# Expert 0 in high and low parts of the rounded type, its weights split during the gated attention

**Profile.** The page is one execution under the profiler, slowest core; times in us unless marked ns, Lnnn a source line. Parts: engine busy times, 40 slices in busy tenths (PEclk is TensorE's granted clock), DMA queues, the critical chain, the costliest instruction groups (busy, mean ns, idle before and its releaser), DMA issues.

```text
span 383.1 us, 8928 instructions; the slowest of 8 cores (378.2 to 383.1 us)
## 1 busy us (share of the span) xinstructions
PE 359.2 (94%) x3416; PEld 316.6 (83%) x3416; DVE 268.7 (70%) x695; ACT 226.8 (59%) x560; POOL 79.3 (21%) x129
## 2 busy tenths in 40 slices
PE   1999898999979999999998999999999999999997
PEld 0899567987769887699876887788889999999996
DVE  5736895767857678775878766557625879998871
ACT  3632686527785367863575746664844697666560
POOL 3350266202480222812124010100000000000000
PEclk9988999999999999999999999999999999999999
DMA  6947696431643305524059033600603966654000
GB/s 185 322 180 261 253 270 227 166 122 65 193 175 131 130 3 197 233 87 173 3 219 373 8 105 118 226 3 0 217 8 116 317 220 217 219 193 148 1 3 27
DMA packets 25818, 58.54 MB, mean 153 GB/s; under 512 B 4144, under 2 KB 16560, under 8 KB 25648
## 3 DMA queue, kind: packets, MB, share of 16 engines
q1 hardware_dynamic: 25072, 57.57, 43.6%
q10 hardware_dynamic: 704, 0.40, 0.4%
HBM read 38.01 MB, written 0.26 MB: 100 GB/s over the span
## 4 chain that ended last, share of the span: by engine, by line
PE 75%; SPq 7%; DMA 7%; DVE 4%; issue 3%; ACT 2%; POOL 0%; ACTq 0%; DVEq 0%; POOLq 0%
PE bank L364 17%; PE bank L1450 10%; PE bank L1411 10%; PE bank L415 8%; DMA stack<-KT_low 6%; SPq L266 6%; PE bank L435 5%; PE bank L908 5%; PE bank L973 4%; PE bank L401 3%; PE bank L389 2%; PE bank L1393 2%; PE bank L935 2%; SPq L255 2%; PE bank L1433 2%
## 5 line engine op out<-in xcount | busy, mean ns | idle before, releaser
L666 DVE CUSTOM_DVE_ANT_0 probs<-bank,bias 128x400 f32<-128x400 f32 (+2 forms) x128 | 70.8, 570 | 28.5 <-PE bank L401 27.1
L572 ACT ACTIVATE probs<-probs,neg_max 128x802 f32<-128x802 f32 x64 | 61.7, 965 | 23.4 <-DVE neg_max L671 23.3
L415 PE MATMUL bank<-ident,probs 128*128 128x128 f32 (+1 forms) x416 | 65.8, 280 | 2.5 <-ACT probs L572 2.5
L415 PEld LDWEIGHTS bank<-ident,probs 128*128 128x128 f32 (+1 forms) x416 | 46.7, 140 | 14.3 <-issue 7.7
L401 PE MATMUL bank<-stack,QS 128*128 128x400 f32 (+1 forms) x128 | 45.3, 389 | 4.0 <-DVE top L666 3.3
L540 ACT COPY PT<-bank 128x512 f32<-128x512 f32 x64 | 33.6, 525 | 23.5 <-PE bank L415 22.9
L435 PE MATMUL bank<-PT,V 128*32 128x128 f32 (+1 forms) x832 | 37.8, 280 | 2.5 <-ACT PT L540 2.5
L540 DVE COPY PT<-bank 128x512 f32<-128x512 f32 x48 | 32.9, 686 | 7.0 <-PE bank L415 6.9
L324 POOL TENSOR_TENSOR QS<-queries,pairmask 128x128 fp32r<-128x128 f32 x32 | 14.4, 472 | 108.6 <-PE bank L401 107.9
L435 PEld LDWEIGHTS bank<-PT,V 128*32 128x32 f32 (+1 forms) x832 | 20.3, 108 | 17.3 <-issue 12.3
L1491 ACT ACTIVATE h_raw<-bank,b 128x256 f32<-128x256 f32 x56 | 25.3, 541 | 15.4 <-PE bank L1411 15.4
(11 more groups left out here) (150 smaller groups left out, 856.7 us busy)
## 6 DMA issues: line engine op xcount, KB each, us to landing
raw_w<-in_w SPq DMA_DIRECT2D x16, 1024.0 KB, 7.0
stack<-KT_high SPq DMA_DIRECT2D x64, 200.2 KB, 2.4
stack<-KT_low SPq DMA_DIRECT2D x32, 200.2 KB, 2.4
bias<-in_bias SPq DMA_DIRECT2D x8, 800.5 KB, 10.8
raw_c<-in_ctxT SPq DMA_DIRECT2D x8, 401.0 KB, 6.4
raw_c<-in_ctxT SPq DMA_DIRECT2D x8, 400.0 KB, 7.6
a_wo<-in_a_wo SPq DMA_DIRECT2D x1, 2048.0 KB, 10.5
a_wq<-in_a_wq SPq DMA_DIRECT2D x1, 1536.0 KB, 8.9
```

The lines of the kernel that those rows point to most:

```text
L415: last = nc.tensor.transpose(turn_bank[r][0:n, (t % 2) * D + i * P:(t % 2) * D + (i + 1) * P], probs[a % 2][:, i, t * P:t * P + n], ident[ ...
L572: nc.scalar.activation(probs[r][:, i, at:to], probs[r][:, i, at:to], ACT.Exp, bias=neg_max[r][:, i:i + 1], accum_out=total[r][:, i, half:h ...
L666: nc.vector.tensor_tensor_reduce(probs[r][:, i, at:at + n], score_bank[m % 2][:, 0:n], bias[:, 2 * a + i, at:at + n], 1.0, LOWEST, ALU.add ...
```

**Timings so far.**

| what | value |
|---|---|
| time, median of 3 runs | 382.93 us (382.88 to 384.11) |
| the profiled execution | 384.87 us; span of the slowest core 383.1 us |
| TensorE matmul busy | 359.2 us, 94% of the span |
| VectorE busy | 268.7 us, 70% |
| ScalarE busy | 226.8 us, 59% |
| one low part of a weight (128x2048) on VectorE, L1310 | 2.29 us |
| one high part of a weight (128x2048) on ScalarE / VectorE, L1467 | 1.93 / 1.22 us |
| the two high parts of one turned tile on ScalarE, L1347 | 0.46 us |
| the two low parts of one turned tile on VectorE, L1353 | 0.49 us |

**Reference program.**

```python
logits = flat_x @ W_router + b_router
top_vals, top_idx = jax.lax.top_k(logits, TOP_K)           # TOP_K = 2 of 8
...
router_weights = jax.nn.softmax(sparse_logits, axis=-1)
for e in range(NUM_EXPERTS):
    expert_mask = jnp.any(top_idx == e, axis=-1)
    h = jax.nn.relu(flat_x @ W1[e] + b1[e])                # 256 -> 1024
    y = h @ W2[e] + b2[e]                                  # 1024 -> 256
    w = router_weights[:, e] * expert_mask.astype(x.dtype)
    final_output = final_output + y * w[:, None]
```

**Change tried.** Expert 0 is computed as the others are: its weights are split into high and low parts, its two products take the three rounded matmuls each, and its hidden values are kept as high and low parts in buffer 0 of `hT`. ScalarE makes the high parts of its weights at steps 2 and 3 of the gated attention, VectorE the low parts at steps 3 and 5. The first product still goes tile by tile, now with `three` on 128 columns of `allT`. The loads of the raw weights of expert 2 onward come in plain order, each as soon as the low part two experts back was taken. The float32 path of expert 0 is gone.

```diff
--- before.py
+++ after.py
@@ -80,6 +80,7 @@
 FILL_AFTER = {1: [0, 1], 2: [2, 3, 4], 3: [5, 6]}
 PROJECTED = max(FILL_AFTER) + 1
 
+FIRST_HIGH_AT, FIRST_LOW_AT = {2: 0, 3: 1}, {3: 0, 5: 1}
 FIRST_SUMS_AT, FIRST_NORM_AT, TURN_FIRST_AT, KEEP_FIRST_AT = KV + 2, KV + 3, KV + 4, KV + 5
 SUM_STEPS = 2
 LN = 3
@@ -1241,7 +1242,6 @@
     xn, xnT = sb(beside, "f_xn", [P, NT, D]), sb(beside, "f_xnT", [P, KC, TOK])
     allT = pair(beside, "allT", [P, KC, TOK])
     h_raw = [sb(rest, f"h_raw{r}", [P, 2, TOK]) for r in range(RAW_H)]
-    h_whole = sb(Region(rest.at, rest.end), "h_whole", [P, FC, TOK])
     hT = [pair(rest, f"hT{r}", [P, FC, TOK]) for r in range(2)]
     up_bank, down_bank, turn_bank, route_bank = bank[0:4], bank[4:6], bank[4:6], bank[6]
 
@@ -1271,10 +1271,8 @@
     def sync(sp):
         def load_weights(e, n):
 
-            if e == 2:
-                sp.wait_ge(*((down_filled, NT) if n else (up_filled, UPB)))
-            elif e > 2:
-                sp.wait_ge(w_low[n], e - 2)
+            if e >= 2:
+                sp.wait_ge(w_low[n], e - 1)
             sp.dma_start(raws[n][e % 2][:, :, :], dram[names[n]][e].rearrange("(k p) f -> p k f", p=P)).then_inc(raw_loaded[n][e % 2], 16)
 
 
@@ -1289,14 +1287,12 @@
         sp.wait_ge(*gated["first_tile"])
         for n in range(2):
             load_weights(1, n)
+        load_weights(2, 0)
 
         sp.wait_ge(*gated["added"])
         sp.dma_start(b2[:, :, :], dram["b2"]).then_inc(b2_loaded, 16)
-        load_weights(2, 0)
-        load_weights(3, 0)
-        load_weights(3, 1)
         load_weights(2, 1)
-        for e in range(4, NE):
+        for e in range(3, NE):
             for n in range(2):
                 load_weights(e, n)
         for j in range(NT):
@@ -1306,7 +1302,7 @@
 
     def weights_low(eng, engine, e, n):
         w = ws[n][e % 2]
-        eng.wait_ge(w_high[n], e)
+        eng.wait_ge(w_high[n], e + 1)
         engine.tensor_tensor(w[1][:, :, :], raws[n][e % 2][:, :, :], w[0][:, :, :].bitcast(F32), ALU.subtract).then_inc(w_low[n], 1)
 
     def norm_sums(dve, j):
@@ -1358,6 +1354,8 @@
             turn_normed(pe, 0)
 
     def meanwhile_scalar(act, n):
+        if n in FIRST_HIGH_AT:
+            weights_high(act, nc.scalar.copy, 0, FIRST_HIGH_AT[n])
         if n == KEEP_FIRST_AT:
             keep_whole(act, 0)
             keep_high(act, 0)
@@ -1368,6 +1366,8 @@
             norm_sums(dve, 0)
         if n == FIRST_NORM_AT:
             norm(dve, 0)
+        if n in FIRST_LOW_AT:
+            weights_low(dve, nc.vector, 0, FIRST_LOW_AT[n])
         if n == KEEP_FIRST_AT:
             keep_low(dve, 0)
 
@@ -1385,37 +1385,23 @@
         last.then_inc(r_filled, 1)
 
     def tensor(pe):
-        def up_whole(j, q):
-
-            for half in range(2):
-                f, at = 2 * q + half, half * TOK + j * P
-                for k in range(KC):
-                    last = nc.tensor.matmul(up_bank[q][:, at:at + P], raw_w1[0][:, k, f * P:(f + 1) * P], of_tile(xnT, j, k),
-                                            start=(k == 0), stop=(k == KC - 1))
-            return last
-
-
-        route(pe, 0)
-        pe.wait_ge(raw_loaded[0][0], 16)
-        for q in range(UPB):
-            up_whole(0, q)
-        turn_normed(pe, 1)
-        pe.wait_ge(xT_kept, KC * NT)
-        for q in range(UPB):
-            up_whole(1, q).then_inc(up_filled, 1)
-        route(pe, 1)
-
         def three(to, left, right, n_k):
             todo = [(k, x, y) for k in range(n_k) for x, y in ((0, 0), (0, 1), (1, 0))]
             for i, (k, x, y) in enumerate(todo):
                 last = nc.tensor.matmul(to, left(k, x), right(k, y), start=(i == 0), stop=(i == len(todo) - 1))
             return last
 
+        def first_up(j, q):
+
+            for half in range(2):
+                f, at = 2 * q + half, half * TOK + j * P
+                last = three(up_bank[q][:, at:at + P], lambda k, x: w1[0][x][:, k, f * P:(f + 1) * P],
+                             lambda k, y: of_tile(allT[y], j, k), KC)
+            return last
+
         def up(e):
             r = e % 2
-            if e == 1:
-                pe.wait_ge(all_kept, KC * NT)
-            pe.wait_ge(w_low[0], e)
+            pe.wait_ge(w_low[0], e + 1)
             for q in range(UPB):
                 pe.wait_ge(up_read, UPB * (e - 1) + q + 1)
                 for half in range(2):
@@ -1424,59 +1410,48 @@
                                  lambda k, y: allT[y][:, k, :], KC)
                 last.then_inc(up_filled, 1)
 
-        def down_whole():
-
-            pe.wait_ge(raw_loaded[1][0], 16)
-            pe.wait_ge(up_read, UPB)
-            for j in range(NT):
-                for f in range(FC):
-                    last = nc.tensor.matmul(down_to(0, j), h_whole[:, f, j * P:(j + 1) * P], raw_w2[0][:, f, :],
-                                            start=(f == 0), stop=(f == FC - 1))
-                last.then_inc(down_filled, 1)
-
         def down(e):
             r = e % 2
-            pe.wait_ge(w_low[1], e)
+            pe.wait_ge(w_low[1], e + 1)
             if e < NE - 1:
-                pe.wait_ge(h_kept, UPB * e)
+                pe.wait_ge(h_kept, UPB * (e + 1))
             if e >= 2:
                 pe.wait_ge(added, share_place(e - 2, NT - 1) + 1)
             for j in range(NT):
                 for f in range(FC):
                     if e == NE - 1 and j == 0 and f % 2 == 0:
 
-                        pe.wait_ge(h_kept, UPB * (e - 1) + f // 2 + 1)
+                        pe.wait_ge(h_kept, UPB * e + f // 2 + 1)
                     for i, (x, y) in enumerate(((0, 0), (0, 1), (1, 0))):
                         last = nc.tensor.matmul(down_to(e, j), hT[r][x][:, f, j * P:(j + 1) * P], w2[r][y][:, f, :],
                                                 start=(f == 0 and i == 0), stop=(f == FC - 1 and i == 2))
                 last.then_inc(down_filled, 1)
 
+        route(pe, 0)
+        pe.wait_ge(w_low[0], 1)
+        pe.wait_ge(all_kept, KC)
+        for q in range(UPB):
+            first_up(0, q)
+        turn_normed(pe, 1)
+        pe.wait_ge(all_kept, KC * NT)
+        for q in range(UPB):
+            first_up(1, q).then_inc(up_filled, 1)
+        route(pe, 1)
         for e in range(1, NE):
             up(e)
-            if e == 1:
-                down_whole()
-            else:
-                down(e - 1)
+            down(e - 1)
         down(NE - 1)
 
     def weights_high(eng, copy, e, n):
 
         eng.wait_ge(raw_loaded[n][e % 2], 16 * (e // 2 + 1))
-        if e > 2:
+        if e >= 2:
             eng.wait_ge(*((down_filled, NT * (e - 1)) if n else (up_filled, UPB * (e - 1))))
         copy(ws[n][e % 2][0][:, :, :], raws[n][e % 2][:, :, :]).then_inc(w_high[n], 1)
 
     def scalar(act):
         keep_whole(act, 1)
         keep_high(act, 1)
-
-        def relu_whole():
-            for q in range(UPB):
-                act.wait_ge(up_filled, q + 1)
-                for half in range(2):
-                    last = nc.scalar.activation(h_whole[:, 2 * q + half, :], up_bank[q][:, half * TOK:(half + 1) * TOK], ACT.Relu,
-                                                bias=b1[:, 0, 2 * q + half:2 * q + half + 1])
-                last.then_inc(up_read, 1)
 
         def relu(e):
             r = e % 2
@@ -1484,8 +1459,8 @@
                 act.wait_ge(down_filled, NT * (e - 1))
             for q in range(UPB):
                 act.wait_ge(up_filled, UPB * e + q + 1)
-                if e >= 2:
-                    act.wait_ge(h_kept, UPB * (e - 2) + q + 1)
+                if e:
+                    act.wait_ge(h_kept, UPB * (e - 1) + q + 1)
                 for to in (h_raw[q][:, :, :], hT[r][0][:, 2 * q:2 * q + 2, :]):
                     for half in range(2):
                         last = nc.scalar.activation(to[:, half, :], up_bank[q][:, half * TOK:(half + 1) * TOK], ACT.Relu,
@@ -1493,7 +1468,7 @@
                 last.then_inc(up_read, 1)
 
         act.wait_ge(loaded, 64)
-        relu_whole()
+        relu(0)
         act.wait_ge(r_step, 2 * NT + 2)
         nc.scalar.activation(logit[:, :, :], logit[:, :, :], ACT.Exp).then_inc(r_exp, 1)
         weights_high(act, nc.scalar.copy, 2, 0)
@@ -1564,6 +1539,7 @@
                 to_x(share_place(e, j), j, down_to(e, j), e)
 
         weights_low(dve, nc.vector, 1, 0)
+        h_low(0)
         shares(dve)
         dve.wait_ge(b2_loaded, 16)
         add_b2(0)
```

**Outcome.** Run time went up by 3.2%.

| what | before | after |
|---|---|---|
| median on the same chip | 383.52 us | 395.37 us (395.12 to 396.27, 4 runs) |
| ratio | 1 | 1.0316, 95% interval 1.0277 to 1.0355 |
| span of the profiled core | 383.1 us | 393.5 us |
| TensorE busy | 359.2 us | 367.3 us |

A forecast was written before the change was run, and what follows sets the result against it. The prediction took TensorE to set the time where the change acts, so its added work and waits are paid in full: -1.15 + 3.7 + 0.8 + 2.5 = +5.9 us, giving 388.8 us, range 384.6 to 393.5.

The forecast's parts named there:

- First term: Expert 0's two products on TensorE: first product 3.7 us longer over two tiles, second product 1.15 us shorter.
- Second term: Second tile's first product of expert 0 also waits for its input's rounded and low parts: about 0.8 us more.
- Third term: Gated attention: VectorE's subtractions delay the last scaling, so TensorE waits 2 to 2.6 us.
- VectorE's chain to expert 2's first weight: Low part of that weight ready about 312.6 us, wanted about 313: adds nothing, but would swallow most of a gain.
- The rival upwards: Rounded matmuls lose their speed at 128 columns and take some 215 ns; time near 398 us.
- The rival to the other side: 128-column matmuls take half of 120 ns, the subtraction falls into a gap: TensorE's sum -2.1 us, 380.9 us.

**Why the prediction was wrong.**

The forecast was slower, 388.8 us with a range up to 393.5; 395.37 us was measured. The direction and most terms held; the step that failed is that TensorE's clock was taken as full throughout, and what was summed had no term for it. A fall to half the clock cost about 7 of the 11.9 us.

**Main cause.** In the slowest profiled core the granted clock dropped from 1.00 to 0.50 (2.4 to 1.2 GHz) about 0.4 us into the second tile's first product of expert 0 and came back more than 13 us later. The same 48 matmuls took 5.41 us for the first tile and 10.20 us for the second. With what stands behind them at the low clock it is 6.6 of the 10.4 us by which the spans differ. What the engine did before: 5.4 us of rounded matmuls that pass 128 columns in 113 ns, where those of 256 columns take 118 to 120 ns, then a pause of 1.35 us, then the same matmuls again. At this place it took both. With ten 256-column matmuls put into the pause the clock stayed at 1.00 in all eight cores and the kernel took 1.0124 times the time of the kernel before, against 1.0294 on the same chip with the pause open and one subtraction moved, and 1.0316 for the change as it is. With expert 0's first product back in float32, the pause left as long and one load moved in the queue, the clock held there in every core and the kernel took 387.45 us against 395.28 us for the changed kernel on the same chip; 3.3 us of that is the shorter product itself. A longer pause needs no such matmuls: with both tiles taken at once in 256 columns TensorE paused nearly 4 us, and the clock fell in all eight cores. The Trainium skill, TensorE: Matmul & The Clock Gate, Part 1: The HAM clock gate, says that the gate follows how busy TensorE has been recently; the trace agrees in that the clock went after a stretch of matmuls that pass half the columns in about the same time, and returned under the dense 256-column matmuls, but the profile's busy share alone does not show it, since TensorE counts as 100% busy in the 128-column stretch.

**First term, expert 0's own matmuls: +2.55 us forecast (+3.7 and -1.15).** At the full clock it was right: the first tile went from 3.67 to 5.41 us, +1.74 against +1.85 forecast, and the second product from 6.91 to 5.66 us, -1.25 against -1.15. The second tile's at the full clock is +1.6 (3.84 to 5.41), so the term is +2.1 in all. The reason given, that the load of 128 weight columns bounds a 128-column matmul, fits: loads still take 192 ns from begin to end, and the matmuls start every 113 ns. The Trainium skill, TensorE: Matmul & The Clock Gate, LDWEIGHTS (loading the stationary operand), gives columns / 1.2 ns, 107 ns for 128 columns as an estimate from the page; the trace's 113 ns stands just above it.

**Second term, the longer pause before the second tile: +0.8 us.** It was +0.72 us (0.63 to 1.35). Its price was right and its meaning missed: the pause is one of the two things that pulled the clock down.

**Third term, the two subtractions in the gated attention, the second ahead of the last scaling: +2 to 2.6 us.** It was +2.0 us: from the start of the last large projection to the router's product TensorE took 25.1 us against 23.1 before, in all eight cores. The place was right and the size stands at the low end of the range; the sum used 2.5. With the second subtraction moved behind the scaling the stretch took 23.7 us, so 1.4 us of the 2.0 were that one's and 0.6 the first one's; the clock fell all the same.

**VectorE's chain to expert 2's first weight.** It was put a few tenths of a microsecond before TensorE's need, so that it adds nothing, and said to swallow most of a gain. At the full clock TensorE waited 0.45 us for it, so the first half missed by under 1 us; once the float32 product made TensorE earlier it waited 1.85 us, as the second half said.

**The rival upwards.** The forecast named 215 ns for a rounded matmul of 128 columns as a form that loses its speed, and near 398 us. The second tile's matmuls did take 212 ns, but the first tile's, of the same form, took 113 ns: it was the clock, not the form. The rival to the other side, matmuls of half the length and no wait in the gated attention, did not come (its terms add up to -1.9 us, not to -2.1).

The terms at the full clock add up to 1.74 + 1.6 + 0.72 + 2.0 - 1.25 = 4.8 us, 5.3 with VectorE's wait. The kernel with the filled pause, at a ratio of 1.0124 (1.0102 to 1.0145), would be 4.8 us (3.9 to 5.6) above 383.5. That is what the forecast's sum of 5.9 us should be held against; the other 7 us of the 11.9 are the clock.

Left open: why two cores of the profiled execution, with the same instructions and the same 1.35 us pause, kept the full clock; no run varied the start of the stretch alone. Open too is what in the rounded 128-column matmuls counts: the float32 product that held the clock differs from them in form and is also shorter, 3.67 us a tile against 5.41, and no run changed one without the other.

**What to carry to other kernels.**

Matmuls that load 128 weight columns for 128 moving columns count as busy in the profile but do half the work in their time; before moving to a form that needs more of them, look for a wait of TensorE in their midst, and read the granted clock of each core, not only the mean. If the wait can't go, other matmuls in it may be cheaper than the idle time, or one product of full width behind the whole wait (ratio 1.0106 here, against 1.0124 with the pause filled). Read a delay from the starts of the same instructions before and after: the profile listed 1.4 us of idle time where TensorE was 2.0 us later. A part placed on an idle engine "during" another stage is paid for where it stands in that engine's order: behind the last piece of work that the critical engine waits for, the subtraction cost TensorE 1.4 us less in that stretch. That the kernel's time fell with it is not shown.

**What the runs showed of the hardware.**

- Rounded matmuls of 128x128 weights start every 113 ns with 128 columns and every 118 to 120 ns with 256, at the full clock. Halving the columns saved 4 to 6%.
- The clock fell with no idle stretch of TensorE listed in the 20 us before it longer than 1.22 us, while the engine was listed as busy. In the profiled core it stayed at 0.50 for 13 us, 9.4 us of them in the 128-column matmuls, and rose only in the 256-column ones.
- The fall varies: six of eight cores in one profiled execution and seven of eight in another, and none to two of eight kept a mean of 1.00 in the four executions of the first measurement. In the first profile the cores that kept the clock ended near 382.6 us, as much as 11 us before the slowest.
- With both tiles taken at once, a pause of nearly 4 us brought the clock down in all eight cores, in one of them 2.2 us after it began; a wholly idle 1.85 us behind 256-column matmuls did so in three of eight.
- Float32 matmuls are listed as two instructions each, of 115 ns with 128 columns and 216 ns with 256: their time follows the columns, which that of the rounded ones does not.
- Ten useless matmuls, 1.18 us of TensorE time, took 6 to 7 us off a kernel (402.9 against 409.5 us with the pause open; those two differ also in the place of one subtraction, which spared the latter 1.4 us of delay).
